# Reordering the opening attention phase: scores and exponentials ahead of later groups' normalisation, one inversion for two groups

## The diff under test

In the opening, x is loaded ahead of everything else on its queue, its first group in two halves. Groups 2 and 3 are aggregated each for itself and inverted together in one chain of 8 tiles. The normalised tiles are signalled one by one, the scores' mask is accumulated first and the key halves after it, each as its transposed half arrives. The maxima, exponentials and value products of each group stand earlier in the orders of their engines, the normalisation of the later groups behind them. The reduction of the mask to validity is dropped: the operation that multiplied by it now compares the negated maximum with 5.0e29. The statistics of group 2's new x move into the next block. The weights are still split by ScalarE and VectorE.

```diff
--- before.py
+++ after.py
@@ -90,13 +90,15 @@
         instruction.then_inc(self.chain, 1)
         ve.wait_ge(self.chain, self.links)
 
-    def invert(self, ve, tiles):
-
-
-        c = slice(tiles[0], tiles[-1] + 1)
+    def aggregate(self, ve, tiles):
         for t in tiles:
             last = ve.bn_aggr(self.mv[:, t], self.st[:, t])
         self.link(ve, last)
+
+    def invert(self, ve, tiles):
+
+
+        c = slice(tiles[0], tiles[-1] + 1)
         self.link(ve, ve.tensor_scalar(self.va[:, c], self.mv[:, c, 1], LN_EPS, None, ALU.add))
         rsqrt_steps(ve, lambda instruction: self.link(ve, instruction), self.va[:, c], self.rs[:, c], self.nt[:, c],
                     self.nu[:, c])
@@ -116,13 +118,13 @@
     def act_tiles(self, act, e, g, xn, of):
 
 
-        act.wait_ge(self.inverse, GROUPS + 2 * of - 1)
+        act.wait_ge(self.inverse, GROUPS + 2 * of - 2)
         for b in range(GROUP):
             t = g * GROUP + b
             last = act.activation(e.Y[:, t], e.X[:, t], ACT.Identity, scale=self.rs[:, t:t + 1], bias=self.shift[:, t:t + 1])
         last.then_inc(self.y_done, 1)
         act.wait_ge(self.y_done, g + 1)
-        act.wait_ge(self.inverse, GROUPS + 2 * of)
+        act.wait_ge(self.inverse, GROUPS + 2 * of - 1)
         for b in range(GROUP):
             t = g * GROUP + b
             last = act.activation(xn[:, b], e.Y[:, t], ACT.Copy, scale=self.rr[:, t:t + 1])
@@ -177,7 +179,6 @@
         mask8 = sb("mask8", [P, BATCHES * P], U8)
 
         mbias = mw.hi[:].rearrange("p j c -> p (j c)")[:, 0:BATCHES * P]
-        valid = sb("valid", [P, BATCHES])
         nmax, sums, rec = (sb(n, [P, BATCHES]) for n in ("nmax", "sums", "rec"))
         xn = sb("xn", [P, 2, GROUP, D])
         lnT = later[:, KT * BATCHES * P:KT * (BATCHES * P + 2 * GW)].rearrange("p (a k c) -> p a k c", a=2, k=KT)
@@ -186,7 +187,7 @@
         bank = [ctx.enter_context(nc.psum_tensor(f"a_bank{i}", [P, GW], F32)) for i in range(8)]
         xT_ps, sc_ps, pT_ps, av_ps = bank[0:2], bank[2:4], bank[6:8], bank[4:6]
 
-        x_in = [sem(f"x_in{g}") for g in range(GROUPS)]
+        x_half, x_in = sem("x_half"), [sem(f"x_in{g}") for g in range(GROUPS)]
 
         ctx_in, ctxT_in = ([sem(f"{n}{g}") for g in range(2)] for n in ("ctx_in", "ctxT_in"))
         mask_in, ln1_in = sem("mask_in"), sem("ln1_in")
@@ -201,6 +202,13 @@
             tiles = slice(g * GROUP, (g + 1) * GROUP)
             sp.dma_start(e.X[:, tiles], ins["x"][tiles].rearrange("b p d -> p b d")).then_inc(x_in[g], 16)
 
+        def sp_x_first(sp):
+
+
+            for n, half in enumerate((x_half, x_in[0])):
+                tiles = slice(2 * n, 2 * n + 2)
+                sp.dma_start(e.X[:, tiles], ins["x"][tiles].rearrange("b p d -> p b d")).then_inc(half, 16)
+
         def sp_ctx(sp, g):
             tiles = slice(g * GROUP, (g + 1) * GROUP)
             sp.dma_start(ctxn[:, tiles], ins["ctx"][tiles].rearrange("b p d -> p b d")).then_inc(ctx_in[min(g, 1)], 16)
@@ -211,12 +219,12 @@
         with nc.Block() as block:
             @block.sync
             def _(sp):
-                sp_x(sp, 0)
+                sp_x_first(sp)
                 sp_x(sp, 1)
+                sp_x(sp, 2)
+                sp_x(sp, 3)
                 sp_ctx(sp, 0)
-                sp_x(sp, 2)
                 sp_weights(sp, 0)
-                sp_x(sp, 3)
                 sp_ctx(sp, 1)
                 sp_weights(sp, 1)
                 sp_ctx(sp, 2)
@@ -248,14 +256,13 @@
                 act.activation(flat(w.hi[:, n]), flat(w.raw[:, n]), ACT.Copy).then_inc(w_hi, 1)
 
             def act_xn(act, g):
-                act.wait_ge(gn.inverse, g + 1)
+                act.wait_ge(gn.inverse, min(g, 2) + 1)
                 if g >= 2:
                     act.wait_ge(x_turned, g - 1)
                 for b in range(GROUP):
                     t = g * GROUP + b
-                    last = act.activation(xn[:, g % 2, b], e.X[:, t], ACT.Identity, scale=gn.rs[:, t:t + 1],
-                                          bias=gn.shift[:, t:t + 1])
-                last.then_inc(ln_out, 1)
+                    act.activation(xn[:, g % 2, b], e.X[:, t], ACT.Identity, scale=gn.rs[:, t:t + 1],
+                                   bias=gn.shift[:, t:t + 1]).then_inc(ln_out, 1)
 
             def act_lnT(act, g):
 
@@ -290,50 +297,53 @@
                 act_xn(act, 0)
                 act_lnT(act, 0)
                 act_xn(act, 1)
+                act_exp(act, 0)
                 act_lnT(act, 1)
+                act_pT(act, 0)
                 act_xn(act, 2)
-                act_exp(act, 0)
-                act_pT(act, 0)
+                act_exp(act, 1)
                 act_lnT(act, 2)
+                act_pT(act, 1)
+                act_xn(act, 3)
                 act_weights(act, 0)
-                act_xn(act, 3)
-                act_exp(act, 1)
                 act_lnT(act, 3)
-                act_pT(act, 1)
-                act_weights(act, 1)
-                act.wait_ge(x_turned, 3)
-                gn.act_tiles(act, e, 0, xn[:, 0], 1)
                 act_exp(act, 2)
                 act_pT(act, 2)
+                act_weights(act, 1)
+                act_exp(act, 3)
+                act.wait_ge(x_turned, 3)
+                act_pT(act, 3)
+                gn.act_tiles(act, e, 0, xn[:, 0], 1)
                 act.wait_ge(ln1_in, 16)
                 gn.act_high(act, w, 0, xT_ps)
-                act_exp(act, 3)
-                act_pT(act, 3)
 
             def pe_turn_x(pe, g):
-                pe.wait_ge(ln_out, g + 1)
                 if g >= 1:
                     pe.wait_ge(lnT_out, KT * g)
-                for k in range(KT):
-                    for b in range(GROUP):
+                for b in range(GROUP):
+                    pe.wait_ge(ln_out, GROUP * g + b + 1)
+                    for k in range(KT):
                         mm = pe.transpose(xT_ps[k][:, b * P:(b + 1) * P], xn[:, g % 2, b, k * P:(k + 1) * P], e.ident[:])
                 mm.then_inc(x_turned, 1)
 
             def pe_scores(pe, g):
+
+
                 pe.wait_ge(ctxT_in[min(g, 1)], 16 if g == 0 else 16 * (GROUPS - 1))
-                pe.wait_ge(lnT_out, KT * g + KT)
                 if g == 0:
                     pe.wait_ge(consts, 3)
                 if g >= 2:
                     pe.wait_ge(exp_done, GROUP * (g - 1))
-                for b in range(GROUP):
-                    t = g * GROUP + b
-                    for k in range(KT):
-                        pe.matmul(sc_ps[g % 2][:, b * P:(b + 1) * P], lnT[:, g % 2, k, b * P:(b + 1) * P],
-                                  ctxT[:, k, t * P:(t + 1) * P], start=(b == 0 and k == 0), stop=False,
-                                  skip_group_check=True)
-                pe.matmul(sc_ps[g % 2][:], e.ident_r[:], mbias[:, g * GW:(g + 1) * GW], start=False, stop=True,
-                          skip_group_check=True).then_inc(scores_done, 1)
+                pe.matmul(sc_ps[g % 2][:], e.ident_r[:], mbias[:, g * GW:(g + 1) * GW], start=True, stop=False,
+                          skip_group_check=True)
+                for k in range(KT):
+                    pe.wait_ge(lnT_out, KT * g + k + 1)
+                    for b in range(GROUP):
+                        t = g * GROUP + b
+                        mm = pe.matmul(sc_ps[g % 2][:, b * P:(b + 1) * P], lnT[:, g % 2, k, b * P:(b + 1) * P],
+                                       ctxT[:, k, t * P:(t + 1) * P], start=False, stop=(k == KT - 1),
+                                       skip_group_check=True)
+                mm.then_inc(scores_done, 1)
 
             def pe_turn_p(pe, g):
                 pe.wait_ge(exp_done, GROUP * g + GROUP)
@@ -360,28 +370,31 @@
                 pe_scores(pe, 0)
                 pe_turn_x(pe, 1)
                 pe_turn_p(pe, 0)
+                pe_scores(pe, 1)
                 pe_turn_x(pe, 2)
                 pe_av(pe, 0)
-                pe_scores(pe, 1)
+                pe_turn_p(pe, 1)
+                pe_scores(pe, 2)
                 pe_turn_x(pe, 3)
-                pe_scores(pe, 2)
-                pe_turn_p(pe, 1)
                 pe_av(pe, 1)
                 pe_scores(pe, 3)
                 pe_turn_p(pe, 2)
-                pe.wait_ge(lnT_out, KT * GROUPS)
-                gn.pe_turn(pe, e, 0, xn[:, 0], xT_ps)
                 pe_av(pe, 2)
                 pe_turn_p(pe, 3)
                 pe_av(pe, 3)
+                pe.wait_ge(lnT_out, KT * GROUPS)
+                gn.pe_turn(pe, e, 0, xn[:, 0], xT_ps)
 
             @block.vector
             def _(ve):
 
                 def first(g):
+                    if g == 0:
+                        ve.wait_ge(x_half, 16)
+                        group_statistics(ve, gn, e.X, range(2))
                     ve.wait_ge(x_in[g], 16)
-                    gn.link(ve, group_statistics(ve, gn, e.X, group_tiles(g)))
-                    gn.invert(ve, group_tiles(g))
```

(30 more changed lines are left out.)

## What the kernel has to compute

```python
def _layernorm(x, axis=-1, eps=1e-05):
    m = jnp.mean(x, axis=axis, keepdims=True)
    v = jnp.var(x, axis=axis, keepdims=True)
    return (x - m) / jnp.sqrt(v + eps)

def _L0_xattn_ref(hidden_states, memory_tokens, memory_mask):
    scale = 1.0 / jnp.sqrt(jnp.asarray(D, hidden_states.dtype))
    scores = jnp.einsum('bsd,bmd->bsm', hidden_states, memory_tokens) * scale
    scores = jnp.where(memory_mask[:, None, :], scores, -1e+30)
    attn = jax.nn.softmax(scores, axis=-1)
    readout = jnp.einsum('bsm,bmd->bsd', attn, memory_tokens)
    valid_b = jnp.any(memory_mask, axis=-1)
    return jnp.where(valid_b[:, None, None], readout, jnp.zeros_like(readout))

x = x + _L0_xattn_ref(_layernorm(x), ctx_2048, mask_BxS2_bk0)
x = x + _L0_ffn_ref(_layernorm(x), ...)      # opens with rmsnorm(., ln1_w) and q, k, v projections
x = x + _L1_xattn_ref(_layernorm(x), ctx_2048, itok_BxS_0_1023, ...)
x = x + _L1_ffn_ref(_layernorm(x), ...)
```

## Where the time went without the edit

| what | value |
|---|---|
| time, median of 3 runs (lowest to highest) | 1521.84 us (1519.69 to 1522.64) |
| profiled execution's own time | 1521.56 us |
| its span on the core | 1519.8 us |
| TensorE matmuls busy | 1427.4 us (94%) |
| VectorE busy | 853.5 us (56%) |
| ScalarE busy | 716.7 us (47%) |
| GpSimd busy | 646.4 us (43%) |
| mean granted TensorE clock | 0.982 |

### Its profile

One profiled execution on the slowest core, in us unless ns is written; L12 is line 12 of the kernel. 1 busy time (PEld: TensorE's weight loads), 2 busy tenths in 40 slices (PEclk: granted clock), 3 DMA queues, 4 the chain that ended last, 5 costly groups with the idle time before them and its releaser, 6 DMA issues. The chain is left out here.

```text
span 1519.8 us, 25804 instructions
## 1 busy us (share of the span) xinstructions
PE 1427.4 (94%) x9260; PEld 1265.6 (83%) x9260; DVE 853.5 (56%) x1674; ACT 716.7 (47%) x1985; POOL 646.4 (43%) x522
## 2 busy tenths in 40 slices
PE   4799999999999987999999999998799999888997
PEld 4699999989999976888888888885699999767886
DVE  6734334334345774534334443458577778678985
ACT  4665544445444454322222222235577777643443
POOL 0043421331234540456373736432466666434553
PEclk9999999999999998999999999999799999999999
DMA  6201010000000001423132323500111111000000
GB/s 228 108 1 62 22 56 2 1 29 29 1 1 1 2 1 62 94 65 115 62 114 62 94 84 116 175 31 22 35 36 36 35 35 36 15 1 8 14 14 21
DMA packets 37017, 73.20 MB, mean 48 GB/s; under 512 B 6996, under 2 KB 13460, under 8 KB 35384
## 3 DMA queue, kind: packets, MB, share of 16 engines
q1 hardware_dynamic: 35256, 69.16, 14.6%
q10 hardware_dynamic: 1664, 2.76, 0.6%
HBM read 61.27 MB, written 2.24 MB: 42 GB/s over the span
## 5 line engine op out<-in xcount | busy, mean ns | idle before, releaser
L1256 POOL TENSOR_TENSOR in_lo<-inner,in_hi 128x512 fp32r<-128x512 f32 x100 | 129.4, 1294 | 240.0 <-ACT in_hi L1195 240.0
L1190 ACT ACTIVATE m_bank<-m_bank 128x512 f32<-128x512 f32 x100 | 58.1, 582 | 293.9 <-PE m_bank L951 293.9
L1229 DVE TENSOR_TENSOR gated<-m_bank,spread_cw 128x512 f32<-128x512 f32 x100 | 69.2, 692 | 213.6 <-ACT m_bank L1190 210.1
L721 POOL TENSOR_TENSOR b_prob<-b_prob,b_rec 128x512 f32<-128x512 f32 x64 | 66.7, 1042 | 252.7 <-DVE b_rec L684 252.7
L949 PE MATMUL m_bank<-m_hT_hi,m_hi 128*128 128x512 f32 x400 | 160.2, 401 | 0.6 <-DVE gated L1229 0.6
L951 PE MATMUL m_bank<-m_hT_hi,m_lo 128*128 128x512 f32 x400 | 158.9, 397 | 0.0
L950 PE MATMUL m_bank<-m_hT_lo,m_hi 128*128 128x512 f32 x400 | 158.9, 397 | 0.0
L619 ACT ACTIVATE b_prob<-b_prob,b_nmax 128x128 f32<-128x128 f32 x256 | 99.2, 389 | 79.4 <-DVE b_nmax L678 79.4
L951 PE MATMUL m_bank<-m_hi,in_lo 128*128 128x256 f32 x400 | 112.8, 282 | 0.0
L950 PE MATMUL m_bank<-m_lo,in_hi 128*128 128x256 f32 x400 | 112.3, 281 | 0.0
L949 PE MATMUL m_bank<-m_hi,in_hi 128*128 128x256 f32 x400 | 111.8, 280 | 0.0
(11 more groups left out here) (309 smaller groups left out, 4304.2 us busy)
## 6 DMA issues: line engine op xcount, KB each, us to landing
spread_cw<-cw_rows SPq DMA_DIRECT2D x104, 128.0 KB, 2.9
w_raw<-in_w_attn SPq DMA_DIRECT2D x8, 1024.0 KB, 5.9
t_swapped<-t_straight SPq DMA_DIRECT2D x128, 64.0 KB, 2.0
m_raw<-in_w_moe SPq DMA_DIRECT2D x20, 384.0 KB, 3.8
spread_cw<-cw_rows SPq DMA_DIRECT2D x16, 224.0 KB, 2.9
fw_raw<-in_w_ffn SPq DMA_DIRECT2D x1, 3072.0 KB, 9.9
spread_cw<-cw_rows SPq DMA_DIRECT2D x16, 192.0 KB, 2.8
spread_cw<-cw_rows SPq DMA_DIRECT2D x16, 160.0 KB, 2.9
```

Of the source, the lines that this page charges most:

```text
L721: pool.tensor_tensor(prob[:, h], prob[:, h], over_groups(rec[:, j % 2, h]), ALU.mult).then_inc(norm_done, 1)
L1190: act.activation(g_ps[i % 2][:], g_ps[i % 2][:], ACT.Silu).then_inc(silu_done, 1)
L1229: ve.tensor_tensor(gated[:, par], g_ps[par][:], spread_cw[:, j], ALU.mult).then_inc(gated_done, 1)
L1256: pool.tensor_tensor(in_lo[:, i % RING], inner[:, i % 2], in_hi[:, i % RING].bitcast(F32), ALU.subtract).then_inc(in_lod, 1)
```

## Forecast, written ahead of the run

The opening was taken as one long chain among three engines, VectorE the fullest. Removed VectorE work of 6.05 us less about 1.7 of new waiting gave about 4.3: 1521.84 - 4.3 = 1517.5 us, range 1514.5 to 1520.5.

## On the chip

The edit hardly moved the run time (-0.29%).

The changed kernel took 1519.34 us (median of 20 runs, 1514.79 to 1524.35) against 1523.99 us for the kernel before (20 runs beside it, 1519.43 to 1528.32): 4.65 us less, ratio 0.9971 with a 95% interval of 0.996 to 0.9983. The profiled execution has a span of 1516.1 us against 1519.8 us, 3.7 us less, which lies within that interval (2.6 to 6.1 us). In the table, a projection is a matmul of the next block on TensorE, the masked scores are VectorE's additions of the causal mask to the scores of that block's attention, and Y is the normalised x to which that layer adds its output.

What follows compares the result with a forecast made beforehand.

Steps and rivals of the forecast that it cites:

- the end of the opening moves and the later phases keep their work: Opening, to about 60.9 us: one long chain among three engines; whatever its end moves, the whole kernel should move.
- The sum of 6.05 us of removed VectorE work: VectorE in the opening: loses 2.28 us of mask reduction, 2.36 of inversion and 1.41 of statistics, 6.05 us together.
- The inversion chain saved by merging two groups: VectorE in the opening: groups 2 and 3 share one inversion, which saves one chain of 2.36 us.
- The reduction, counted at 2.28: VectorE in the opening: the mask's reduction to validity, 2.28 us, is gone, folded into an operation already there.
- The third group's statistics: VectorE at the opening's end: these statistics, 1.41 us, move behind the block's end.
- The earlier scores and maxima: Later groups in the opening: reordering brings them forward, the last maxima from 51.24 to near 44 us.
- The 1.7 us of new waiting at the opening's end: After the third group's addition: last value product, transposes, ScalarE's high and VectorE's low parts in series cost 1.7 us.
- The moved statistics cost nothing in the next block: Head of the next block: the third group's statistics are free, since TensorE has a projection's work there.
- The named danger, TensorE at its lower clock in the scores: Opening: smaller score portions keep TensorE slow, each group's scores and products over a microsecond longer; leaves 1522 us.

## Looking back

### Why the prediction was right in its total and wrong in its steps

**The cause of the gain.** The kernel gained 4.65 us (interval 2.6 to 6.1 us, from 0.17% to 0.40% of 1523.99) because the opening ends 5.08 us earlier: the next block's first projection starts at 55.85 in place of 60.93 us in the profiles. Of this 1.42 us is lost again before that block's first masked scores, and the 3.66 us left lie within the interval. The opening's gain needs the new order and the removal of the mask's reduction together:

| kernel | first projection starts, us | earlier by, us |
|---|---|---|
| before | 60.93 | |
| old order, reduction removed and statistics moved | 59.96 | 0.97 |
| new order, statistics moved, reduction kept | 59.54 | 1.39 |
| new order, statistics moved, reduction removed | 55.85 | 5.08 |

In the new order each round of scores, maxima and exponentials hangs on the first maxima: on TensorE the second group's scores stand behind the transposes of the first group's probabilities, which need these maxima. VectorE is full up to them, from 13.57 to 21.38 us. What is put ahead of them is paid at the end, with more on top: the reduction of 2.28 us cost 3.69 us when put back (0.33 of it because x came later in that run), and an inversion swapped to the front of the first maxima, with no work added, moved these by 2.36 us and the end by 3.37. In both, the part on top, about 1 us, goes with TensorE's slow stretches, in the second round of scores in the one and at the opening's end in the other; with one profile each, its size is not settled. In the old order the removal moved the end by 0.97 us, and the rest of it became waiting, for x (0.80 us) and for TensorE. With the 0.33 us of x taken off, the opening's 5.08 us are 3.36 us for the reduction within the new order and 1.72 us for all the rest. What the earlier loads of x, the signal by tile and the order of TensorE each add to that rest was not separated.

**The predicted time, 1517.5 us with a range of 1514.5 to 1520.5, against 1519.34 measured: inside the range.** The forecast started from a median of 1521.84. The median of the kernel before was itself 1523.99 in these runs, so the predicted saving of 4.3 us is met by 4.65.

**That the end of the opening moves and the later phases keep their work: right.** The maxima of the last group came at 42.14 us, where about 44 was expected, in place of 51.24 before the change, and from the next block's first masked scores on the 3.66 us stood to the end of the span. The loss at the border of the blocks was not foreseen.

**The sum of 6.05 us of removed VectorE work: wrong, step by step.** The prediction added up three pieces of VectorE's work, each at its full duration. The inversion chain saved by merging two groups, counted at 2.36 us, is worth nothing: with two chains in its place the next block began at 55.83 us. The reduction, counted at 2.28, cost 3.69 when it was put back in the new order (0.33 of that because x came later in that run). The third group's statistics, moved out of the opening and counted at 1.41, cost its end 0.47 us when put back, 0.37 of which was x as well. The earlier scores and maxima, which the prediction named and gave no price, belong to the 1.72 us of the rest. That the sum, less the 1.7 us of waiting, came near the measured gain is luck, by cancelling: two terms too large, one too small, one left out, and a loss that stood elsewhere. The Trainium skill's page "VectorE: DVE Perf Modes", in its section "Rules for kernel authors", advises to minimise the number of operations in a chain. The trace agrees as far as a chain's own duration goes: twelve operations took 2.38 us on 8 tiles and 2.33 us on 4. But here the saved chain would have run while VectorE waited 3.35 us for scores, and what a shorter chain is worth is read from that wait.

**The 1.7 us of new waiting at the opening's end, where the last value product, transposes and the split of the normalised tiles follow one another: wrong place.** VectorE waits 1.25 us for the last value product, less than the 1.82 before. The loss came after the border.

**The moved statistics cost nothing in the next block: off by 0.27 us.** They stand ahead of VectorE's copies of the projected v and push them back: from the projection's start to the masked scores it takes 9.79 us with TensorE fast, 9.52 before.

**The named danger, TensorE at its lower clock in the scores: wrong place too.** From 26 to 42 us the granted clock rose from 0.81 to 0.93. It fell at the opening's end, 0.81 to 0.72 in 42 to 60 us, and the first seven matmuls of the projection took 0.56 to 0.76 us (granted clock 0.51) where they had taken 0.39 to 0.47 (1.00). With the preceding gap of 2.66 us filled by 18 transposes of the identity they took 0.39 from the second on, and the loss shrank by 1.15 us.

### What to carry to other kernels

In a chain over several engines a removed operation is worth what stands behind it: look for the stretch where its engine has no wait up to the next hand-over, and for a wait later on that would swallow it. Try removal and reordering together, since here each alone moved the opening's end by one to two microseconds and both by five. When a stage ends earlier, look at the first matmuls of the next one: some of the gain may be paid back in TensorE's clock.

### What the runs showed that was not expected

- A delay ahead of TensorE came back larger. With the mask's reduction put back, the first maxima came 2.67 us later and the second ones 3.61 us later, because after 5.63 us of idleness, in place of 3.30, TensorE ran at its lower level (granted clock 0.50): the transposes of the probabilities took 1.11 us and not 0.66, and the scores behind them 3.62 us and not 3.28.
- The number of slow matmuls at the head of the projection varied between kernels. It was seven after the change, with the reduction put back and with two chains, with a gap of 2.66 us ahead in all three, and fourteen with the third group's statistics put back, with a gap of 2.90 us. With the inversion ahead of the first maxima the gap was 2.62 us, and the first four ran at the higher level, the slow ones only after them. The Trainium skill's page "TensorE: Matmul & The Clock Gate", in the section "What's actually happening", says that the count of matmuls at the lower clock in one kernel changes from run to run (6, 11 or 14 there), with the phase of the clock gate at the kernel's start. Seven and fourteen are of that size, but with one profile of each kernel the traces can't tell it from an effect of the kernels' different gaps and orders.
- Loading the first group in two halves did not bring it sooner as a whole. The first half was in use at 6.10 us, the second at 9.46, while the whole group in one load was in use at 6.90; the second group came at 13.57 against 12.71. What of this the split did, and what the other loads queued behind, was not tried. VectorE has no wait from the second group's statistics to the first maxima, so the 0.86 us by which these start later stand on the way that sets the opening's end; in two of the single runs x was 0.37 and 0.41 us later still, and the first maxima came 0.38 and 0.42 us later.
